# A turned attention tile: one tensor over two PSUM banks, with one copy and one subtraction of 1024 columns

**Trace summary.** How to read it: one execution, slowest core, us unless ns; L and a number is a source line. 1 busy time by engine, 2 the same in 40 slices (tenths; PEclk the granted TensorE clock), 3 DMA queues, 4 the chain that set the end, 5 groups by cost and what they waited for, 6 DMA issues and landing times.

```text
span 2836.6 us, 41497 instructions
## 1 busy us (share of the span) xinstructions
PE 2685.7 (95%) x14794; PEld 2292.9 (81%) x14794; DVE 2027.3 (71%) x4517; ACT 1561.6 (55%) x2900; POOL 1273.3 (45%) x1392
## 2 busy tenths in 40 slices
PE   3928999999999999999999999999999999999997
PEld 3717888888888888888888888888888888888886
DVE  4256687786868678686868778686867868686735
ACT  0233665756475665656466575647556565746624
POOL 1113455453545455354545545354555535454532
PEclk9959999999999999999999999999999999999999
DMA  4024030220404021130403022040402113040200
GB/s 144 1 80 134 1 119 31 70 79 8 142 1 149 1 86 64 32 118 1 149 1 118 32 72 78 7 143 1 149 1 86 64 32 118 1 149 1 75 1 15
DMA packets 205501, 181.06 MB, mean 64 GB/s; under 512 B 17616, under 2 KB 186992, under 8 KB 205296
## 3 DMA queue, kind: packets, MB, share of 16 engines
q1 hardware_dynamic: 197728, 177.06, 19.4%
q10 hardware_dynamic: 7568, 1.34, 0.3%
HBM read 161.17 MB, written 17.19 MB: 63 GB/s over the span
## 4 chain that ended last, share of the span: by engine, by line
PE 67%; DVE 15%; ACT 7%; issue 3%; POOL 1%; DMA 1%; SPq 0%; ACTq 0%; DVEq 0%; POOLq 0%
PE bank L754 9%; PE bank L758 9%; PE bank L755 9%; PE bank L819 8%; PE bank L804 6%; PE bank L809 6%; PE bank L805 6%; PE bank L833 5%; PE bank L705 4%; DVE stat L1347 3%; PE bank L837 3%; DVE x_odd L1362 2%; DVE x_even L1362 2%; DVE hid L1431 2%; PE bank L719 2%
## 5 line engine op out<-in xcount | busy, mean ns | idle before, releaser
L754 PE MATMUL bank<-mt_hi,x_hi 128*128 128x512 f32 x1536 | 629.1, 410 | 0.0
L758 PE MATMUL bank<-mt_hi,x_lo 128*128 128x512 f32 x1536 | 602.6, 392 | 0.0
L755 PE MATMUL bank<-mt_lo,x_hi 128*128 128x512 f32 x1536 | 599.7, 390 | 0.0
L1177 POOL TENSOR_TENSOR rstd<-ve,neg_half 128x4 f32<-128x4 f32 x128 | 164.1, 1282 | 437.0 <-DVE ve L1355 435.4
L758 PEld LDWEIGHTS bank<-mt_hi,x_lo 128*128 128x128 f32 x1536 | 288.8, 188 | 63.7
L754 PEld LDWEIGHTS bank<-mt_hi,x_hi 128*128 128x128 f32 x1536 | 289.6, 189 | 53.7 <-ACT scratch L1048 4.2
L755 PEld LDWEIGHTS bank<-mt_lo,x_hi 128*128 128x128 f32 x1536 | 290.2, 189 | 50.8
L804 PE MATMUL bank<-a_hi,W_lo 128*128 128x512 f32 x768 | 319.5, 416 | 1.7
L1415 DVE TENSOR_TENSOR sq_sum<-sq_sum,scratch 128x512 f32<-128x512 f32 x224 | 154.8, 691 | 227.3 <-ACT scratch L1048 227.3
L805 PE MATMUL bank<-a_hi,W_hi 128*128 128x512 f32 x768 | 303.3, 395 | 0.0
L976 ACT ACTIVATE mt_hi<-bank 128x512 fp32r<-128x512 f32 x256 | 153.4, 599 | 243.9 <-PE bank L719 243.9
(11 more groups left out here) (147 smaller groups left out, 6153.8 us busy)
## 6 DMA issues: line engine op xcount, KB each, us to landing
att<-in_adj SPq DMA_DIRECT2D x128, 512.0 KB, 7.8
adj_col<-in_adj SPq DMA_DIRECT2D x256, 256.0 KB, 3.0
out<-x_even SPq DMA_DIRECT2D x64, 128.0 KB, 2.9
out<-x_odd SPq DMA_DIRECT2D x64, 128.0 KB, 2.8
x_even<-in_x SPq DMA_DIRECT2D x56, 128.0 KB, 4.7
x_odd<-in_x SPq DMA_DIRECT2D x56, 128.0 KB, 3.6
G<-in_L_gnn_W SPq DMA_DIRECT2D x2, 2560.0 KB, 13.5
W_f<-in_L_gnn_W SPq DMA_DIRECT2D x1, 1024.0 KB, 9.1
```

Of the source, the lines that this page charges most:

```text
L754: nc.tensor.matmul(dst[:], hi, mt_hi[:, k, cols], start=k == 0, stop=False)
L755: nc.tensor.matmul(dst[:], hi, mt_lo[:, k, cols], start=False, stop=False)
L758: mm = nc.tensor.matmul(dst[:], lo, mt_hi[:, k, cols], start=False, stop=done)
L1177: nc.gpsimd.tensor_tensor(rstd[:, norm, own], ve[:, norm, own], neg_half[:, 0:4], ALU.pow)\
```

**Old kernel.**

- median of 3 runs: 2834.61 us (2833.07 to 2835.61)
- profiled execution: 2838.37 us, span 2836.6 us
- mean granted TensorE clock: 0.980
- TensorE matmul busy: 2685.7 us (95% of the span)
- VectorE busy: 2027.3 us (71%)
- ScalarE busy: 1561.6 us (55%)
- GpSimd busy: 1273.3 us (45%)
- chain that ended last: PE 67%, DVE 15%, ACT 7%, issue 3%

**Computes.**

```python
x = layernorm(x + L0(x, adj))            # graph convolutions over the first 25 nodes
# L1: attention
z = einsum('bni,oi->bno', x, W) + bW
e = ai + swapaxes(aj, 1, 2)
e = where(e >= 0, e, 0.2 * e)
att = where(adjs > 0, e, -9.0e15)
att = softmax(concatenate([att, sink], -1), -1)[:, :, :n]
x = layernorm(x + einsum('bnm,bmo->bno', att, z))
x = layernorm(x + L2(x, adj))            # ((1 + eps) x + adj @ x), W1, relu, W2
x = layernorm(x + L3(x, adj))            # (eps x + adj @ x), W1, rmsnorm, silu, W2
```

**Patch.** Banks 4 and 5 become one PSUM tensor `turn_pair` of two banks. Its two halves still serve the turns of `adj` and of `aj` one by one. For an attention tile ScalarE now waits until both halves are written and copies 1024 columns at once, VectorE subtracts 1024 columns at once, and one semaphore says that both halves are free. The counts on the other semaphores follow from that, and a turn of `adj` waits for the new semaphore as well.

```diff
-        banks = [ctx.enter_context(nc.psum_tensor(f"bank{i}", [P, HALF], F32)) for i in range(8)]
+        banks = [ctx.enter_context(nc.psum_tensor(f"bank{i}", [P, HALF], F32)) for i in range(4)]
+        turn_pair = ctx.enter_context(nc.psum_tensor("turn_pair", [P, 2, HALF], F32))
+        banks += [turn_pair[:, i, :] for i in range(2)]
+        banks += [ctx.enter_context(nc.psum_tensor(f"bank{i}", [P, HALF], F32)) for i in range(6, 8)]
...
             def turn_att(b, k):
                 for i in range(2):
-                    turn_free(i, turn_att_use(b, k))
+
+                    if k == 0:
+                        turn_free(i, aj_read(b) + 1)
+                    else:
+                        pe.wait_ge(s_pair_free, b * NT + k)
...
                 i = col_bank(k, h)
-                turn_free(i, turn_col_use(b, k, h))
+                pe.wait_ge(s_pair_free, (b + 1) * NT)
+                turn_free(i, col_read(b, k, h))
...
-            def turned(use):
-                for i in range(2):
-                    pe.wait_ge(s_turn_free[i], use + 1)
+            def turned(b, k):
+                pe.wait_ge(s_pair_free, b * NT + k + 1)
...
             def turn_hi(b, k):
                 for i in range(2):
                     act.wait_ge(s_turned[i], turn_att_use(b, k) + 1)
-                    nc.scalar.activation(mt_hi[:, k, half_cols(i)], turn_bank[i][:], ACT.Copy)\
-                      .then_inc(s_turn_hi[i], 1)
+                nc.scalar.activation(mt_hi[:, k, :], turn_pair[:].rearrange("p i n -> p (i n)"), ACT.Copy)\
+                  .then_inc(s_pair_hi, 1)
...
             def turn_lo(b, k):
-                for i in range(2):
-                    dve.wait_ge(s_turn_hi[i], hi_use(b, k) + 1)
-                    cols = half_cols(i)
-                    nc.vector.tensor_tensor(mt_lo[:, k, cols], turn_bank[i][:], mt_hi[:, k, cols].bitcast(F32),
-                                            ALU.subtract).then_inc(s_turn_free[i], 1)
+                dve.wait_ge(s_pair_hi, b * NT + k + 1)
+                nc.vector.tensor_tensor(mt_lo[:, k, :], turn_pair[:].rearrange("p i n -> p (i n)"),
+                                        mt_hi[:, k, :].bitcast(F32), ALU.subtract).then_inc(s_pair_free, 1)
```

More of the change, by code:

```diff
@@ L83, in adj_resnorm @@
                W22, W23_hi, W23_lo, b12, b13, rms_col, bW_row, b22_row, b23_row, v_rows, c_cols,
-               cI2, gapI, neg_half, x, adj, x_l0, out)
+               cI2, gapI, neg_half, turn_pair, x, adj, x_l0, out)
 def prologue(nc, ctx, sem, banks, ident, ones, WT_hi, WT_lo, W12_hi, W12_lo, W13_hi, W13_lo,
@@ L452, in layers @@
            W22, W23_hi, W23_lo, b12, b13, rms_col, bW_row, b22_row, b23_row, v_rows, c_cols,
-           cI2, gapI, neg_half, x, adj, x_l0, out):
+           cI2, gapI, neg_half, turn_pair, x, adj, x_l0, out):
     att = sb("att", [P, NT, NODES])
@@ L510, in layers @@
     s_turn_hi = [sem(f"turn_bank_hi_taken{i}") for i in range(2)]
+    s_pair_hi, s_pair_free = sem("turn_pair_hi_taken"), sem("turn_pair_read")
     s_turn_free = [sem(f"turn_bank_read{i}") for i in range(2)]
@@ L536, in layers, with aj_read @@
     COL_AT = {0: (6, 0), 1: (7, 0), 4: (0, 1), 5: (1, 1), 6: (2, 1)}
-    USES = 2 * NT + 1
+    USES = NT + 1
     def turn_att_use(b, k):
-        return b * USES + 1 + k
+        return b * (2 * NT + 1) + 1 + k
     def turn_aj_use(b):
+        return b * (2 * NT + 1)
+    def aj_read(b):
         return b * USES
@@ L550, in turn_col_use, with col_read @@
     def turn_col_use(b, k, h):
-        return b * USES + 1 + NT + (h * NT + k) // 2
-    def hi_use(b, k):
-        return b * 2 * NT + k
+        return b * (2 * NT + 1) + 1 + NT + (h * NT + k) // 2
+    def col_read(b, k, h):
+        return b * USES + 1 + (h * NT + k) // 2
     def hi_col_use(b, k, h):
-        return b * 2 * NT + NT + (h * NT + k) // 2
+        return b * NT + (h * NT + k) // 2
     def used_count(b, k, h):
@@ L722, in col_turned @@
             def col_turned(b, k, h):
-                pe.wait_ge(s_turn_free[col_bank(k, h)], turn_col_use(b, k, h) + 1)
+                pe.wait_ge(s_turn_free[col_bank(k, h)], col_read(b, k, h) + 1)
             def aj_rows(b, first):
@@ L728, in aj_rows @@
                     if not first:
-                        turn_free(i, turn_aj_use(b))
+                        turn_free(i, aj_read(b))
                     for j in HALF_TILES:
@@ L869, in graph @@
                     x_ready(b, 1, k)
-                    turned(turn_att_use(b, k))
+                    turned(b, k)
                     agg_step(b, 1, k, 0, None if first or k else (s_sq, b * 2 * HT3))
@@ L1010, in leaky @@
                     for i in range(2):
-                        act.wait_ge(s_turn_free[i], turn_aj_use(b) + 1)
+                        act.wait_ge(s_turn_free[i], aj_read(b) + 1)
                 nc.scalar.activation(att[:, t, :], aj_row[:], ACT.Prelu, bias=ai[:, t:t + 1], alpha=SLOPE)\
```

**Effect.** Run time went up by 0.7%.

The changed kernel takes 2854.22 us (median of 4 runs, 2853.15 to 2858.22) against 2835.11 us before (4 runs, 2833.07 to 2836.57): a ratio of 1.007, 95% interval 1.0053 to 1.0088, so 19.1 us slower. The direction was forecast, the size was not: 2847.5 was predicted, with 2852.5 as the upper end.

A forecast was written before the change was run, and what follows sets the result against it. TensorE was taken to bound the kernel, busy for 95% of the span. 12 us for the first graph plus 1 net for the others made 13 on 2834.6: 2847.5 us predicted, range 2840.5 to 2852.5.

The forecast's parts named there:

- 12 us for the first graph: First graph's eight attention turns: loss of overlap between the two banks, at mostly the lower clock, costs about 12 us.
- 1 for the others: Other 15 graphs: 2 us of TensorE waits less some savings on copies and subtractions, 1 us net.
- The mechanism and the place: First graph's turns, with no other work between: transposes, one copy and one subtraction stand in series, 4.4 us a period.
- Their sum: First graph's seven periods in series at 4.4 us: 30.9 us, 13.7 more than before; 7.3 if at full clock.
- marked down to 12: First graph's turns: lower clock nearly throughout and copies slightly shorter than the pair, so about 12 us, not 13.7.
- 2 us of waiting: Last turn in the other 15 graphs: TensorE waits 0.1 to 0.2 us for the preceding tile's later subtraction, 2 us total.
- The strongest way to the other side: ScalarE saves 0.1 us at each of 120 later tiles; TensorE takes all 12 us, about 2836; no separate chance.

**Why the prediction was too low.**

The main cause of the 19 us is that the eight attention tiles of the first graph, which TensorE turns with no other work between them, lost their overlap. Before, the first PSUM bank came free while the second was still read, and a tile took 2.46 us. With one copy and one subtraction of both banks, eight transposes (1.97 us), the copy (1.02) and the subtraction (1.22) stand in series with 0.19 of handovers, 4.40 us a tile. With the change kept for the first graph alone the kernel was 13.6 us slower than before. With the change everywhere, but the odd tiles of the first graph turned into a second pair of banks, it was as fast as before (ratio 0.9998, 0.9989 to 1.0007), although copies and subtractions were just as wide: its first graph was 3.4 us faster than before, which made up for the later graphs. The Trainium skill, in "Perfetto Trace Analysis", section "Optimizing Tensor Performance", has independent matmul groups rotate through different PSUM banks so that the evacuation of one overlaps the next group; the trace agrees, with 4.40 us a tile without the rotation and 2.00 with two pairs.

Point by point, the forecast being 12 us for the first graph and 1 for the others, 13 in all:

- The mechanism and the place were right: it was said that the first graph's eight turns would go into series. Their sum, with TensorE at its lower clock, came to 13.7 us, and 13.6 were measured, from 17.2 to 30.8 us for seven tiles; that it fits so well is in part luck, as copy and subtraction were 0.13 us shorter than put down and the handovers 0.09 longer. This sum was then marked down to 12, for a clock that is low "nearly throughout" and for shorter copies, and that step failed, by 1.6 us. The clock was granted at 0.50 in all of this stretch, which is 1.2 of 2.4 GHz, and the shorter copies were made up for by the handovers.
- The largest miss is a term that was left out, put at nothing without a reason: what comes behind the turns. The products that follow took 12.5 instead of 11.0 us, at a granted clock of 0.87 instead of 1.00, and the column turns after them (those of `adj`) 18.5 instead of 17.5, at 0.63 instead of 0.80, so that the first graph cost 16.0 us, not 12. With matmuls added that nothing reads, so that TensorE paused less, the clock was at 1.00 in the turns, a tile took 3.5 us, the products 11.0 and the column turns 18.0; the kernel was 10.4 us over before and not 19.1. The products' share is so shown to be the clock's, that of the column turns in part.
- For the later graphs 2 us of waiting were forecast, at the last of the eight turns, and 1 us net. The place was wrong. The last turn lost 0.07 us a graph, and the third 0.36: the second tile's subtraction stands late in VectorE's order, behind a square, and the third tile's transposes had started in the first bank while the second was still subtracted. With the change in the later graphs alone the kernel was 3.6 us slower (ratio 1.0009, 1.0000 to 1.0019), and fifteen waits of 0.2 us stood at the third turns. They vanished when that subtraction was moved ahead of the square, and the later graphs then lost nothing more in the trace.
- The strongest way to the other side, that ScalarE would save 0.1 us at each later tile and give 12 us back, did not come about. One copy of 1.03 us stands in place of a pair of 1.09, and one subtraction of 1.22 in place of 1.28, and TensorE's turns came forward by 0.1 us at one place in a graph, the fifth turn.

So the sum should have read 13.6 + 2.5 in the first graph and some 3 in the others, 19 us. The two parts, run each by itself, add to 17.2 us; the remaining 2 are within what these kernels vary by, and no cause was shown for them.

In "Perfetto Trace Analysis", section "Optimizing Scalar/DVE Operations", the Trainium skill says that where ScalarE and VectorE are not saturated but cause bubbles on other engines, breaking up instructions may let work complete sooner. This trace agrees from the other side: ScalarE was busy for 55% and VectorE for 71% of the span, and joining their instructions raised TensorE's wait at a turn of the first graph from at most 1.0 to 2.4 us.

**What to carry to other kernels.**

Two half-size evictions are also a handshake: they hand back the first buffer while the second is still in use. Before they are joined, look for the stretches in which the producer has nothing else to do and waits for that buffer, and write out the period there as a series; where banks are idle, a second pair keeps both the wide instruction and the overlap. Then price the pauses twice, once as waiting and once as the clock at which the matmuls behind them start.

**What was not expected of the hardware.**

The full clock was granted while TensorE did nothing but transposes. In the kernel with two pairs that was so from 201.95 to 216.81 us, with pauses of at most 0.73 us; the granted clock was 0.51 up to 210.70 and 1.00 from there, and eight transposes fell from 1.94 to 1.09 us:

```profile
201.95:210.70 8.75, 7.32 (x32) 6.38 (x32) 4.63 (x6) 4.85 (x8) 2.90 (x4) 0.51 0.01 2
210.70:216.81 6.11, 4.13 (x33) 3.42 (x33) 3.99 (x4) 4.71 (x8) 2.18 (x3) 1.00 0.00 0
```

In the kernel before, with pauses of 0.56 to 0.96 us between tiles, the clock was at 1.00 for 3.4 us of its turns only (211.23 to 214.64) and at 0.50 for the rest. In the changed kernel, with 2.43 us of pause before each tile, it stayed at 0.50 through all eight. The Trainium skill, in "TensorE: Matmul & The Clock Gate", section "Part 4: PE-mode transpose", says that the full clock doesn't engage for matmuls in transpose mode. The trace shows the transposes of this kernel as matmuls of `att` with `ident`, and not whether they run in that mode; for them the second window above shows the full clock, and the measurement decides.
